# Own due times for the first two batches in the instruction plan, and the conversion and shift of the adjacency moved from VectorE into ScalarE's logarithm

## What was changed

Three things change together. The plan gets four new constants: the due times of batch 1's layer 0 tiles move 41.11 us earlier, those of batch 0's layer 1 17.9 us earlier, those of batch 1's layer 1 36.62 us later, those of batch 0's row maxima and layer 3 7.61 us later; the last batch's lead goes from 94.93 to 94.31. The VectorE stage `eps` goes away. In its place ScalarE does a third pass: a Relu that reads the integers and writes floats, then the logarithm with 1e-6 as its bias, then the exponential. `pow` now waits for the adjacency alone, and `edm` waits for the power and for `abs8`, and reads the integers.

```diff
-LAST_AHEAD = 94.93
+LAST_AHEAD = 94.31
+TILES_1 = -41.11
+ONE_0 = -17.9
+ONE_1 = 36.62
+THREE_0 = -7.61
...
-                hi=1.01, mrw=0.2, mxe=1.25, mln=0.25, u3=0.52, ex=0.49, rc=1.26, adjt=0.3, pow=2.2),
+                hi=1.01, mrw=0.2, mxe=1.25, mln=0.25, u3=0.52, ex=0.49, rc=1.26, adjt=0.3, pow=3.3),
...
-        ahead = LAST_AHEAD if last else 0.0
-        self.tiles = b * SLOT
-        self.one = b * SLOT + ONE_AT
+        ahead = LAST_AHEAD if last else THREE_0 if b == 0 else 0.0
+        self.tiles = b * SLOT + (TILES_1 if b == 1 else 0.0)
+        self.one = b * SLOT + ONE_AT + {0: ONE_0, 1: ONE_1}.get(b, 0.0)
         self.two = b * SLOT + TWO_AT
         self.maxima = b * SLOT + MAXIMA_AT - ahead
         self.three = b * SLOT + THREE_AT - ahead
...
         step(t, ("abs8", it), ("adjt", it))
-        step(t, ("eps", it), ("abs8", it))
-        step(t + 2.0, ("pow", it), ("eps", it), when(it >= 2, "edm", it - 2))
-        step(t + 4.0, ("edm", it), ("pow", it))
+        step(t + 2.0, ("pow", it), ("adjt", it), when(it >= 2, "edm", it - 2))
+        step(t + 4.0, ("edm", it), ("pow", it), ("abs8", it))
...
-                    act.wait_ge(s_eps, t + 1)
-                    nc.scalar.activation(pair[:, 2 + t % 2, :], first_edges[t], ACT.Ln).then_inc(s_ln, 1)
-                    act.wait_ge(s_ln, t + 1)
+                    act.wait_ge(s_adjT[t], 16)
+                    nc.scalar.activation(pair[:, 2 + t % 2, :], first_edges[t].bitcast(I32), ACT.Relu).then_inc(s_ln, 1)
+                    act.wait_ge(s_ln, 2 * t + 1)
+                    nc.scalar.activation(pair[:, 2 + t % 2, :], pair[:, 2 + t % 2, :], ACT.Ln, bias=consts[:, 3:4]).then_inc(s_ln, 1)
+                    act.wait_ge(s_ln, 2 * t + 2)
                     nc.scalar.activation(pair[:, 2 + t % 2, :], pair[:, 2 + t % 2, :], ACT.Exp, scale=betac[:, 1:2]).then_inc(s_pw, 1)
...
-                elif name == "eps":
-                    t, = key
-                    dve.wait_ge(s_abs8, t + 1)
-                    nc.vector.tensor_scalar(first_edges[t], first_edges[t].bitcast(I32), 0.0, EPS_LOG, ALU.max, ALU.add)\
-                        .then_inc(s_eps, 1)
                 elif name == "edm":
                     t, = key
                     dve.wait_ge(s_pw, t + 1)
-                    nc.vector.scalar_tensor_tensor(first_edges[t], first_edges[t], EPS_LOG, pair[:, 2 + t % 2, :],
+                    dve.wait_ge(s_abs8, t + 1)
+                    nc.vector.scalar_tensor_tensor(first_edges[t], first_edges[t].bitcast(I32), 0.0, pair[:, 2 + t % 2, :],
                                                    ALU.is_gt, ALU.mult).then_inc(s_ed, 1)
```

More of the change, by code:

```diff
@@ L57 @@
     "act": dict(pres=1.1, gev=0.92, gev1=0.5, htc=0.92, rowc=1.0, rowx=1.15, wg=0.26, rs=0.48, xtc=0.92, rho1=1.12, wg1=0.22,
-                hi=1.01, mrw=0.2, mxe=1.25, mln=0.25, u3=0.52, ex=0.49, rc=1.26, adjt=0.3, pow=2.2),
+                hi=1.01, mrw=0.2, mxe=1.25, mln=0.25, u3=0.52, ex=0.49, rc=1.26, adjt=0.3, pow=3.3),
     "dve": dict(mul=1.25, hn=1.0, xadd=1.12, xadd1=1.26, stat=2.25, gam=4.34, norm=2.15, top=1.4, tau=1.28, dm=0.4,
-                vp=0.7, top1=1.3, dm1=0.25, vm1=0.65, l1=1.35, lo=1.2, vb=1.13, mxr=1.17, mrl=0.2, mto=0.1, mu=0.62, absn=0.6, abs8=0.65, eps=0.67, edm=1.2, lw=3.0),
+                vp=0.7, top1=1.3, dm1=0.25, vm1=0.65, l1=1.35, lo=1.2, vb=1.13, mxr=1.17, mrl=0.2, mto=0.1, mu=0.62, absn=0.6, abs8=0.65, edm=1.2, lw=3.0),
     "pool": dict(clip=1.15, ad=1.35, res=2.35),
@@ L708, in build @@
         s_aset = sem("beta_chain")
-        s_eps = sem("adj_plus_eps")
         s_ln = sem("adj_log")
@@ L953, in _ @@
             nc.gpsimd.memset(consts[:, 2:3], SHIFT).then_inc(s_ones, 1)
-            pool.wait_ge(s_ones, 6)
+            nc.gpsimd.memset(consts[:, 3:4], EPS_LOG).then_inc(s_ones, 1)
+            pool.wait_ge(s_ones, 7)
             for k3 in ks3:
@@ L988, in _ @@
             act.wait_ge(s_b, 1)
-            act.wait_ge(s_ones, 8)
+            act.wait_ge(s_ones, 9)
             nc.scalar.activation(betac[:, 2:3], betac[:, 1:2], ACT.Exp).then_inc(s_aset, 1)
@@ L1452, in _ @@
             pe.wait_ge(s_id, 2)
-            pe.wait_ge(s_ones, 8)
+            pe.wait_ge(s_ones, 9)
             pe.wait_ge(s_set, 1)
```

## The program it belongs to

```python
e = leaky_relu(e_src[..., :, None] + e_dst[..., None, :], 0.2)          # 8 heads
beta = softplus(beta_tilde)
e = e + (beta * log(adj + 1e-6))                                        # the adjacency is the prior, too
e = where(adj > 0, e, finfo.min)
h = softmax(e, axis=-1) @ x_proj
...
x = layernorm(x + layer0(x, adj)); x = layernorm(x + layer1(x, adj))
x = layernorm(x + layer2(x, adj)); x = layernorm(x + layer3(x, adj))
```

## Baseline

| what | value |
|---|---|
| median of 3 runs | 1931.45 us (1929.66 to 1932.43) |
| profiled execution, its own time | 1931.07 us |
| its span in the profile | 1929.0 us |
| PE busy | 1692.5 us (88%) |
| VectorE (DVE) busy | 1624.6 us (84%) |
| ScalarE (ACT) busy | 1171.0 us (61%) |
| GpSimd (POOL) busy | 553.9 us (29%) |
| chain that ended last | PE 52%, DVE 12%, issue 7%, ACT 7% |

### Profiler output for the unedited kernel

How to read it: one execution, slowest core, us unless ns; L and a number is a source line. 1 busy time by engine, 2 the same in 40 slices (tenths; PEclk the granted TensorE clock), 3 DMA queues, 4 the chain that set the end, 5 groups by cost and what they waited for, 6 DMA issues and landing times.

```text
span 1929.0 us, 30803 instructions
## 1 busy us (share of the span) xinstructions
PE 1692.5 (88%) x10360; PEld 673.6 (35%) x10360; DVE 1624.6 (84%) x2819; ACT 1171.0 (61%) x2115; POOL 553.9 (29%) x406
## 2 busy tenths in 40 slices
PE   3567679868899998999899998999899989998997
PEld 1124224422253334433343334333443335322222
DVE  7998898999999899998999899998999686264561
ACT  5011234435755686658655776668655876798885
POOL 1000145322432153304431253304340343154000
PEclk9878789978999999999999999999999999999979
DMA  8443632363227422662227322752145122410210
GB/s 310 134 143 105 186 110 77 117 182 112 91 76 235 137 77 67 183 189 68 83 92 229 112 88 66 213 166 87 55 151 159 37 66 71 110 45 18 77 32 24
DMA packets 164667, 220.89 MB, mean 115 GB/s; under 512 B 11360, under 2 KB 111200, under 8 KB 164512
## 3 DMA queue, kind: packets, MB, share of 16 engines
q1 hardware_dynamic: 163360, 214.74, 36.5%
q10 hardware_dynamic: 1152, 4.19, 0.6%
HBM read 177.61 MB, written 41.16 MB: 113 GB/s over the span
## 4 chain that ended last, share of the span: by engine, by line
PE 52%; DVE 12%; issue 7%; ACT 7%; POOL 2%; DMA 0%; DVEq 0%; SPq 0%; ACTq 0%; POOLq 0%
PE psX L1615 9%; PE psX L1589 9%; PE psX L1590 8%; PE psX L1490 6%; DVE ring L1221 4%; PE psX L1597 4%; PE psX L1545 4%; ACT psX L1104 4%; PE psX L1569 3%; DVE psX L1411 2%; PE psX L1553 2%; ACT pair L1128 2%; PE psX L1628 2%; PE psX L1560 1%; POOL U L974 1%
## 5 line engine op out<-in xcount | busy, mean ns | idle before, releaser
L1128 ACT ACTIVATE pair<-psX 128x512 f32<-128x512 f32 x1024 | 543.8, 601 | 232.6 <-PE psX L1590 229.8
L1221 DVE SCALAR_TENSOR_TENSOR ring<-rho,cj,edges 128x1024 f32<-128x1024 f32 x448 | 601.3, 1386 | 13.7 <-DMA edges<-edge_d 5.6
L964 POOL TENSOR_SCALAR pair<-pair 128x1024 f32<-128x1024 f32 x256 | 309.3, 1217 | 690.3 <-ACT pair L1128 689.5
L1590 PE MATMUL psX<-absent,identb 128*128 128x512 fp8e4 x1024 | 393.5, 384 | 0.0
L1411 DVE CUSTOM_DVE_ANT_0 psX<-psX,absrow 128x1024 f32<-128x1024 f32 x256 | 310.6, 1231 | 88.4 <-PE psX L1569 88.2
L1104 ACT ACTIVATE psX<-psX,mcol 128x1024 f32<-128x1024 f32 x256 | 279.2, 1091 | 100.2 <-DVE mcol L1411 98.5
L1490 PE MATMUL psX<-ring,vp 128*32 128x512 f32 x2048 | 278.9, 659 | 58.9 <-DVE ring L1221 54.8
L1589 PE MATMUL psX<-qs,ks 96*128 96x512 f16 (+1 forms) x768 | 298.0, 388 | 24.4 <-ACT psX L1104 11.1
L1615 PE MATMUL psX<-pair,vals 128*32 128x512 f32 x2048 | 277.2, 607 | 3.8 <-ACT pair L1128 2.1
L974 POOL TENSOR_TENSOR U<-U,chunk 128x512 f32<-128x512 f32 x112 | 179.3, 1601 | 163.0 <-DVE chunk L1439 161.5
L1597 PE MATMUL psX<-pair,ones 128*32 128x512 f32 x1024 | 144.1, 620 | 38.4 <-POOL pair L964 19.7
(11 more groups left out here) (152 smaller groups left out, 1785.3 us busy)
## 6 DMA issues: line engine op xcount, KB each, us to landing
edges<-edge_d SPq DMA_DIRECT2D x112, 512.0 KB, 3.3
rho<-rows_d SPq DMA_DIRECT2D x64, 512.0 KB, 5.7
absrow<-absent_d SPq DMA_DIRECT2D x64, 256.0 KB, 2.6
xb<-xs_d SPq DMA_DIRECT2D x32, 512.0 KB, 5.1
parts_d<-hilo SPq DMA_DIRECT2D x32, 512.0 KB, 3.1
xs_d<-xb SPq DMA_DIRECT2D x24, 512.0 KB, 3.2
ks<-parts_d SPq DMA_DIRECT2D x36, 256.0 KB, 5.8
present<-present_d SPq DMA_DIRECT2D x64, 128.0 KB, 2.1
```

The costliest lines, as they stand in the source:

```text
L964: nc.gpsimd.tensor_scalar(tile, tile, math.exp(CLIP), math.exp(-CLIP), ALU.min, ALU.max).then_inc(s_clip, 1)
L1128: nc.scalar.activation(pair[:, 2 * (m % 2) + h // 2, (h % 2) * HALF:(h % 2 + 1) * HALF], slot(use), ACT.Exp)\
L1221: nc.vector.scalar_tensor_tensor(g_buf(stage), rho_buf(("rho", b, h)), cj[:, b % 2, jt, h:h + 1], edge, ALU.max, ALU.mult).then_inc(s_mul, 1)
L1590: mm(o, identb[:, :], absent[:, jt, cols], start=False, stop=True).then_inc(s_xw, 1)
```

## Expected

VectorE was taken to bound the kernel where edge tiles are made, PE much later. From 1931.5 us, 5 us for the removed conversions and 3.5 us for the due times gave 1923 us, range 1909 to 1938 us.

## Measured

New time over old: 0.9975, so close to no change.

| | before | after |
|---|---|---|
| median of 13 runs each | 1932.43 us (1927.03 to 1939.58) | 1928.21 us (1923.44 to 1930.6) |
| ratio | | 0.9975, 95% interval 0.9965 to 0.9986: by the ratio 4.8 us faster (2.7 to 6.8); the two medians differ by 4.2 |
| span in the profile | 1929.0 us | 1926.3 us |
| VectorE busy | 1624.6 us | 1625.0 us |
| ScalarE busy | 1171.0 us | 1177.9 us |

A forecast was written before the change was run, and what follows sets the result against it.

The forecast's parts named there:

- The sign: Whole kernel: faster than before, at chance 0.63; within 0.2% at 0.15, slower at 0.22.
- First step: Edge tiles, 20 to 40 us: VectorE bounds; removing eight conversions, 5.5 us, starts the multiplications about 5 us earlier.
- Second step: Edge tiles on ScalarE: about 3.3 us each with Relu, against 5.1 us of multiplications per tile, so ScalarE stays ahead.
- Third step: VectorE from 200 to 250 us: batch 1's tiles, due 41 us earlier, fill holes in 6.8 us idle; gain 3.5 us.
- The step from start to end: Start to late PE-full stretch: an early gain reaches the end as earlier PE work and a shorter queue; about 5 us.
- The rival: Before batch 0's layer 1: eight batch 1 multiplications delay PE-feeding layers 12 us, giving 1938 us; chance of slower 0.22.

## Looking back

### Why the prediction came out as it did

The sign and the range were right: 1923 us was forecast, in a range of 1909 to 1938 that held the time of before as well, and 1928.21 us was measured, by the ratio 4.8 us faster than before. Two terms were summed, 5 us for the conversion taken from VectorE and 3.5 us for the new due times. The first brought nothing that can be measured and the second about three times its size, so the errors partly cancelled: that the sum came out near is luck.

**Main cause.** The due times make the kernel faster, and they alone make it 10.3 us faster (ratio 0.9947, 0.9931 to 0.9962). With the conversion alone, at the old due times, the ratio was 0.9997 (0.9984 to 1.0011). Both together gave 0.9975, so the conversion does not add to the due times' gain; by the two ratios it takes back some 5 us of it, about 2 to 9 us when the two intervals are combined as independent. At the old due times its interval runs from 3 us faster to 2 us slower. What exactly it costs, and why that differs between the two plans, stays open; that it adds nothing to the new due times is shown.

| kernel | against before | last exponential of the edge tiles ends | 16th multiplication ends | VectorE busy, 0 to 500 us |
|---|---|---|---|---|
| before | | 39.58 us | 58.59 us | 454.90 us |
| changed | -4.8 us | 47.39 us | 61.70 us | 456.15 us |
| due times alone, conversion still on VectorE | -10.3 us | 39.42 us | 58.43 us | 465.34 us |
| two of the due times alone | -8.3 us | 38.62 us | 57.49 us | 460.59 us |
| conversion alone, planned anew at the old due times | -0.6 us | 46.39 us | 60.71 us | 448.95 us |
| changed, rows and loads ahead of the edge tiles | -7.7 us | 48.19 us | 61.62 us | 458.09 us |
| conversion on ScalarE, every engine's order as before | +10.6 us | 48.10 us | 66.64 us | 440.57 us |
| no conversion on VectorE, no Relu, order as before | -1.5 us | 39.64 us | 58.30 us | 448.26 us |

**First step, wrong: that VectorE bounds the kernel where the edge tiles are made, so that 5.5 us less work there starts the multiplications about 5 us earlier.** In the changed kernel the first of them started 1.4 us later (37.94 against 36.56 us). From 20 to 40 us VectorE worked 19.40 of 20 us before, but ScalarE worked 19.52 of 20 us as well. Two engines were full, and they hand the tiles to each other. With the conversion taken from VectorE and no third pass on ScalarE, in the order of before, VectorE waited 3.2 us for exponentials: it worked 15.88 of 20 us, the sixteenth multiplication ended 0.29 us earlier, and the kernel was 1.5 us faster with an interval that includes no change (3.9 faster to 0.8 slower). ScalarE's figure stood in the same row, and was not used.

**Second step, wrong: that ScalarE, at 3.3 us per tile, stays ahead of the multiplications, which use 5.1 us per tile.** The price was right. In the changed kernel the Relu takes 1.04 to 1.06 us, the logarithm 1.15, the exponential 1.15. The comparison was the wrong one. VectorE's stream does not only multiply; it also holds the eight products with the mask, some ahead of the first multiplication and the rest among the next ones, and each needs ScalarE's exponential. In the changed kernel the eight tiles of three passes end 7.8 us later (47.39 against 39.58 us). With the conversion on ScalarE and every engine's order as before, VectorE stood at seven of the eight products from 15 to 60 us, 10.6 us in all; the sixteenth multiplication ended 8.05 us later, and the whole kernel was 10.6 us slower. (That the two 10.6 are equal is chance.)

The Trainium skill, "ScalarE: Activation LUTs", section "What ACT_TABLE_LOAD costs", gives an ACTIVATE with fixed scale and bias as 186 ns plus 0.833 ns per element, and about 93 ns more for each operand that is read from a column. By that the Relu of 1024 elements would take an estimated 1039 ns and the logarithm with its new bias 1132 ns. The trace agrees: group means of 1046 to 1048 ns for the Relu and 1148 ns for the logarithm, 100 ns apart.

**Third step, right in mechanism, too small: that batch 1's tiles, due earlier, fill holes of VectorE, for 3.5 us.** It was priced from one hole, the 6.8 us idle between 200 and 250 us. From 150 to 350 us VectorE was idle 20.8 of 200 us before and 10.8 us with the due times alone, while 14 more multiplications of layer 0 ran there (89 for 75). That difference, 10.0 us, is close to the gain that was measured, 10.3 us. Two of the due times, batch 1's tiles 41 us earlier and batch 0's layer 1 17.9 us earlier, carried most of the gain: alone they gave 8.3 us (5.0 to 11.6) and took 6.1 us of VectorE's idle time out of 150 to 250 us. The account is not exact for those two: from 250 to 350 us they left VectorE 3.6 us more idle, and over both windows PE was 5.9 us busier. So that batch 1's tiles use holes is shown; how much of the gain each hole brings is not.

A count made afterwards covers all seven altered kernels: VectorE's busy time in the first 500 us (last column of the table), with 5.5 us added where VectorE no longer converts. Against before it is 10.4 us more with the due times alone (10.3 us faster), 6.8 us more in the changed kernel (4.8 us faster), 5.7 us more with two due times (8.3 us faster) and 8.8 us less with the conversion on ScalarE in the order of before (10.6 us slower). In all seven it lies within 2.7 us of the measured change, though each count comes from one profile.

The due times also went with a higher granted clock of PE from 150 to 350 us, 0.91 where it was 0.87, and no run holds the clock fixed, so its part is not separated. It is unlikely to be the main part: of VectorE's listed waits in this stretch those for PE fell only from 8.5 to 6.3 us, while those for edge loads fell from 4.4 to 0.3 us and 3.8 us of waiting without a named releaser went away. Over the first 500 us the clock was 0.87 before and 0.87 with the two due times, which made the kernel 8.3 us faster.

**The step from start to end, right in the main: a gain or a loss early on reaches the end.** With the conversion on ScalarE and every order as before, the first output went out 10.9 us late (696.04 against 685.19 us) and the last 11.6 us late. With the due times alone the second output went out 7.8 us early (889.08 against 896.89 us) and the last 6.5 us early in the profiled runs. PE's work from 500 to 1500 us was 949.69 us before and 948.68 us with the due times alone: a full pipeline passes the shift on, though not as a constant. The changed kernel sent its first output 1.3 us later than before, its second 1.0 us earlier and its last 2.7 us earlier, each from one profile.

**The rival, not seen.** It said that eight multiplications of batch 1 ahead of batch 0's layer 1 would hold the PE-heavy layers back by 12 us. With the due times alone the first output went out at 680.58 us, 4.6 us earlier than before. VectorE had idle time for the multiplications that moved up, and none of the eight outputs came later. That the changed kernel sends its first output at 686.47 us, 1.3 us later than before, goes with the conversion: the same due times with the conversion left on VectorE send it 5.9 us earlier.

**An explanation that fell on the way.** The changed kernel's trace shows the first multiplication waiting 2.39 us for its row, which ScalarE had put behind two edge tiles. With the rows and all loads of the adjacency put first, the multiplication started at 37.31 instead of 37.94 us, the sixteenth ended at 61.62 instead of 61.70 us, and VectorE waited 6.0 us for two exponentials instead. The row was the last thing waited for; ScalarE's three passes took its place as soon as it was gone.

### What to carry to other kernels

When two engines that feed each other are both full in a stretch, as VectorE and ScalarE were here at 19.40 and 19.52 of 20 us, work moved from one to the other can cost there (10.6 us in the order of before), and even work taken away for nothing can gain little (1.5 us); read both engines' columns of the window before pricing either. For work that is moved in an in-order plan, ask which instruction of the receiving side stands in the other engine's stream and when it will be ready, not whether the rates match on average. For due times, look at the limiting engine's idle time over the whole stretch in which orders change, not at one hole. Here that was 20.8 us, of which 10.0 us were filled, and one hole of 6.8 us gave too small a price. It shows where to look and is no forecast, as two of the due times filled 2.5 us of it and gained 8.3 us.

### What was not expected of the hardware

PE's granted clock from 20 to 40 us was 1.00 in the kernel before and 0.50, the lower of its two levels (1.2 of 2.4 GHz), in the run with two of the due times alone, with almost the same PE busy time in that window (5.48 and 5.46 us) and in the ten before it (6.98 and 6.47 us, the clock there 1.00 and 0.90). It was 0.50 in that window, too, in the changed kernel with the rows first and with the conversion on ScalarE in the order of before. By the trace a group of 16 matmuls, each writing 128x68, took 3.68 us in the window both at 1.00 in the kernel before and at 0.50 with the two due times. The sixteenth multiplication still ended 1.1 us earlier with the two due times (57.49 against 58.59 us), so the half clock there cost the start nothing that shows.
